# Attention values of a key step in one piece after the second score-and-unit pair, or in two pieces after the first and the third

## What was changed

`values` gets a second argument, `part`. Part 0 does queries 0 to 255 of the chunk after the pair h = 0, part 1 does queries 256 to 511 after the pair h = 2; before, all queries were done after the pair h = 1. Each part waits for the same probabilities as the whole did. The wait for the copied bank now stands ahead of part 0, the count of finished values behind part 1. In a diagonal block only the queries from column a on are done; with a at 256 or 384 part 0 is empty.

```diff
--- before.py
+++ after.py
@@ -1485,22 +1485,28 @@
                 by_columns(bank[SCORE_BANKS[n % 3]][:, a:CHUNK], k_rows[u][0:ROWS + LEVELS, h, kb * P:(kb + 1) * P],
                            q_rows[u][0:ROWS + LEVELS, qc, h, a:CHUNK], True, True).then_inc(scores_ready, 1)
 
-            def values(s):
+            def values(s, part):
+
                 k, kb = STEPS[s]
                 g, qc = divmod(k, QC)
-                u, a = g % 2, max(kb - TILES * qc, 0) * P
+                a = max(kb - TILES * qc, 0) * P
+                u, a, b = g % 2, max(a, part * CHUNK // 2), (part + 1) * CHUNK // 2
+                if a >= b:
+                    return
                 if s in DIAGONAL_NO:
                     pe.wait_ge(probs_masked, DIAGONAL_NO[s] + 1)
                 else:
                     pe.wait_ge(probs_ready, (s + 1) * HG)
-                if s == FIRSTS[k]:
+                if s == FIRSTS[k] and part == 0:
                     pe.wait_ge(v_loaded[u][qc], 16 * (g // 2 + 1))
                     wait(pe, acc_copied, k)
                 for h in range(HG):
-                    ins = nc.tensor.matmul(psum[32 * h:32 * h + VW, ACC_BANK, a:CHUNK],
-                                           v_in[u][:, kb, h * VW:(h + 1) * VW], probs[s % NPROBS][:, h, a:CHUNK],
-                                           start=s == FIRSTS[k], stop=s == FIRSTS[k] + SIZES[k] - 1)
-                ins.then_inc(values_done, 1)
+                    ins = nc.tensor.matmul(psum[32 * h:32 * h + VW, ACC_BANK, a:b],
+                                           v_in[u][:, kb, h * VW:(h + 1) * VW], probs[s % NPROBS][:, h, a:b],
+                                           start=s == FIRSTS[k] and part == 0,
+                                           stop=s == FIRSTS[k] + SIZES[k] - 1 and part == 1)
+                if part == 1:
+                    ins.then_inc(values_done, 1)
 
             def turn_acc(k):
                 pe.wait_ge(acc_copied, k + 1)
@@ -1624,8 +1630,8 @@
                         scores(p, h)
                     for n in share(units, h, HG):
                         unit(n)
-                    if h == 1 and 0 <= p - 2 < NS:
-                        values(p - 2)
+                    if h in (0, 2) and 0 <= p - 2 < NS:
+                        values(p - 2, h // 2)
                 items(p)
```

## The program it belongs to

```python
q, k, v = heads(layernorm(x) @ Wq), heads(... @ Wk), heads(... @ Wv)
scores = where(causal, q @ k.T, -inf)
attn = softmax(scores / sqrt(256))
x = x + (attn @ v) @ Wo + bo
x = x + mx_quantized(layernorm(x)) @ mx_quantized(weight).T + bias
```

## Baseline

| what | before |
| --- | --- |
| median of three runs | 2031.51 us (2026.51 to 2033.82) |
| profiled execution, its own time | 2027.43 us |
| its span | 2025.7 us |
| TensorE (PE) busy | 1878.4 us, 93% |
| VectorE (DVE) busy | 1706.3 us, 84% |
| ScalarE (ACT) busy | 1342.0 us, 66% |
| GpSimd (POOL) busy | 811.1 us, 40% |
| chain that ended last | PE 56%, DVE 27%, ACT 3% |

### Its profile

One profiled execution on the slowest core, in us unless ns is written; L12 is line 12 of the kernel. 1 busy time (PEld: TensorE's weight loads), 2 busy tenths in 40 slices (PEclk: granted clock), 3 DMA queues, 4 the chain that ended last, 5 costly groups with the idle time before them and its releaser, 6 DMA issues.

```text
span 2025.7 us, 72471 instructions
## 1 busy us (share of the span) xinstructions
PE 1878.4 (93%) x30309; PEld 823.9 (41%) x30309; DVE 1706.3 (84%) x4358; ACT 1342.0 (66%) x2817; POOL 811.1 (40%) x1123
## 2 busy tenths in 40 slices
PE   6799899898999999999999999999999999999994
PEld 2334344343344343534334344434443444444432
DVE  4798897878997979797898979797799899999975
ACT  5357666676776767676676766667666676777660
POOL 4323324231344545454243646444345444211232
PEclk9899999999999999999999999999999999999987
DMA  5442231413132251612414161340613221140000
GB/s 161 124 105 83 60 88 37 116 53 96 41 95 76 72 125 44 142 53 64 114 47 117 38 158 54 79 111 19 161 49 88 68 71 51 39 100 27 11 33 22
DMA packets 173349, 156.51 MB, mean 77 GB/s; under 512 B 43224, under 2 KB 160734, under 8 KB 173022
## 3 DMA queue, kind: packets, MB, share of 16 engines
q1 hardware_dynamic: 173020, 151.88, 27.9%
HBM read 91.89 MB, written 57.02 MB: 74 GB/s over the span
## 4 chain that ended last, share of the span: by engine, by line
PE 56%; DVE 27%; SPq 6%; issue 5%; ACT 3%; POOL 2%; DMA 2%; POOLq 0%; DVEq 0%; ACTq 0%
PE psum L1459 39%; PE psum L1500 15%; DVE max_parts L1202 12%; DVE psum L1197 7%; SPq L677 5%; ACT probs L1015 2%; DVE max_parts L1197 1%; PE psum L1527 1%; ACT acc_sb L1024 1%; PE psum L1519 1%; DVE block_max L1331 1%; DMA qk_scratch<-shop 1%; DVE out_shop L1354 1%; DVE out_shop L1362 1%; DVE stats L1290 1%
## 5 line engine op out<-in xcount | busy, mean ns | idle before, releaser
L1015 ACT ACTIVATE probs<-psum 128x512 f32<-128x512 f32 (+3 forms) x2560 | 1209.9, 538 | 461.3 <-PE psum L1459 448.1
L1202 DVE TENSOR_REDUCE max_parts<-psum 128x1 f32<-128x512 f32 x1536 | 960.1, 682 | 97.8 <-PE psum L1459 93.5
L1459 PE MATMUL psum<-k_rows,q_rows 96*32 96x512 bf16 (+3 forms) x10240 | 851.6, 352 | 65.2 <-DVE max_parts L1197 31.8
L1459 PE MATMUL psum<-q_rows,k_rows 99*32 99x512 bf16 (+3 forms) x10240 | 892.6, 351 | 9.2 <-DMA q_rows<-max_rows 3.9
L1500 PE MATMUL psum<-probs,v_in 128*17 128x512 f32 (+3 forms) x5120 | 591.3, 535 | 15.8 <-ACT acc_sb L1024 15.1
L1197 DVE CUSTOM_DVE_ANT_0 psum<-psum,causal 128x128 f32<-128x128 f32 (+3 forms) x1024 | 475.4, 518 | 97.6 <-PE psum L1459 93.7
L1459 PEld LDWEIGHTS psum<-k_rows,q_rows 96*32 96x32 bf16 x10240 | 280.0, 97 | 475.1 <-DVE max_parts L1202 162.8
L1459 PEld LDWEIGHTS psum<-q_rows,k_rows 99*32 99x32 bf16 x10240 | 282.9, 96 | 402.0 <-ACT probs L1015 209.7
L843 POOL TENSOR_SCALAR_AFFINE_SELECT probs<-probs 128x512 f32<-128x512 f32 x256 | 165.2, 645 | 652.2 <-ACT probs L1015 651.9
L1500 PEld LDWEIGHTS psum<-probs,v_in 128*17 128x17 f32 x5120 | 143.0, 98 | 111.4 <-issue 33.9
L1197 DVE DVE_READ_ACCUMULATOR2_ANT max_parts<- 128x1 f32 x1024 | 145.1, 142 | 0.0
(11 more groups left out here) (157 smaller groups left out, 1205.2 us busy)
## 6 DMA issues: line engine op xcount, KB each, us to landing
q_rows<-qk_scratch SPq DMA_DIRECT2D x384, 64.0 KB, 2.7
k_rows<-qk_scratch SPq DMA_DIRECT2D x384, 64.0 KB, 2.6
qk_scratch<-shop SPq DMA_DIRECT2D x56, 384.0 KB, 3.4
sums_scratch<-acc_sb SPq DMA_DIRECT2D x48, 256.0 KB, 2.3
shop<-in_L_attn_x SPq DMA_DIRECT2D x19, 512.0 KB, 4.4
v_scratch<-shop SPq DMA_DIRECT2D x16, 544.0 KB, 4.3
v_in<-v_scratch SPq DMA_DIRECT2D x64, 136.0 KB, 2.9
out_shop<-in_L_attn_x SPq DMA_DIRECT2D x12, 512.0 KB, 8.7
```

The source lines that it names most:

```text
L1015: nc.scalar.activation(probs[s % NPROBS][:, h, a:CHUNK], bank[SCORE_BANKS[n % 3]][:, a:CHUNK], ACT.Exp, scale=SCALE).then_inc(probs_ready, 1)
L1202: nc.vector.tensor_reduce(max_parts[k % 2][:, first:first + heads, t % TILES, c], ring_bank(UNIT_USE[n])[:, 0:heads * width] .rearrange("p ...
L1459: ins = nc.tensor.matmul(out[r:r + COLUMNS], weights[:, r:r + COLUMNS], moving, start=start, stop=stop)
```

## Timing with the edit

The kernel now needs 0.71% more time.

The changed kernel took 2043.99 us in the median of six runs (2039.65 to 2048.74), the kernel before 2032.66 us beside it (2026.51 to 2036.31). The ratio is 1.0071, with a 95% interval of 1.0054 to 1.0087: slower by 11 to 18 us. The profiled execution has a span of 2041.8 us against 2025.7 us, 16.1 us more, at the same mean granted clock of 0.978.

What follows compares the result with a forecast made beforehand. TensorE was taken to bound the slots with items, VectorE nearly the others. 2031.5 - 22 (spacing) + 13 (bank's wait 12, masks 1) = 2022.5 us, predicted as 2023 us, 8 times in 10 between 1993 and 2050.

Steps and rivals of the forecast that it cites:

- The price of the bank's wait: First values at the 38 waits for the copied bank: each up to 0.4 us longer, 15 us, entered as +12 us.
- The gain of the even spacing: VectorE's idle time behind TensorE and short score waits shrink: about 22 us gained, 0.035 us in each of 640 steps.
- strongest way to the other side: VectorE's waits don't shrink, 63 chunk changes lose 0.4 us each: 2057, clipped to about 2048 us; slower overall given 0.28.
- Narrow pieces at no cost: Values on TensorE: matmuls cost by their width, so the 2560 or so extra ones are priced at nothing.
- The masks: GpSimd's masks have a slot of slack and cost 1 us or so.

## Review

### Why the prediction was wrong

TensorE's fixed order has, in each key step, four pairs of score and unit (a head's scores for ScalarE's exponential, and the same scores the other way round for VectorE's row maximum), the values (probabilities times v, all of a chunk's added up in one bank) and items (projections and transposes of other stages).

The main cause of the slowdown is that the first values of each chunk of 512 queries now stand one pair earlier in TensorE's order, while the copy of the accumulator bank that they need ends where it did. TensorE's idle time put down to that copy went from 15.1 to 31.5 us, and the span from 2025.7 to 2041.8 us. With those first key steps alone put back in one piece behind the second pair (64 of 640), the time was that of the kernel before, ratio 0.9998 (0.9987 to 1.0010). With those alone in two pieces it was 1.0061 (1.0040 to 1.0083), against 1.0071 (1.0054 to 1.0087) for the whole change.

**The price of the bank's wait: the mechanism right, the size near.** The prediction took up to 0.4 us more for each of the 38 waits of before, 15 us, of which a third might be hidden, and entered 12 us; 15 us less a third would have been 10. The kernel with only the first steps split is 12 us above the kernel before (8 to 17 us). The sum came out near with other terms: in the changed kernel the waits are 0.68 us long in the mean instead of 0.40, 0.28 us more and not 0.4, but 46 instead of 38, and their sum rose by 16.4 us. One change of chunk shows the mechanism: 0.66 us of standing still before, 0.98 us after, with 0.73 and 0.74 us from the start of the copy to the start of the values. The scores and units behind the values stand still with them: the next one starts at 1024.08 us, 1.4 us after the last unit had its columns through. The Trainium skill says in "TensorE: Matmul & The Clock Gate", part 2, "What happens when you issue a matmul", that matmuls stay in program order and only weight loads are pulled ahead. The trace agrees: in the 0.98 us ahead of the waiting values none of the scores and units that stand behind them starts.

**The gain of the even spacing: the step that failed.** The prediction took 22 us for it, 0.035 us in each of 640 steps, from a sixth of VectorE's 187 us of idle time behind TensorE and from shorter score waits. With 576 of 640 steps in pieces and the first steps whole in the old place, the time changed by 0 (-2.6 to +2.0 us). Two things cancel there. Both pieces directly behind one another in the old place, without the new spacing, took 3 to 8 us more than the kernel before; measured from there, the spacing gained some 6 us (2 to 9) by my estimate, from the ratios 1.0027 and 0.9998 of two kernels whose 64 first steps differ too. That is about a quarter of what the prediction took, and the pieces' own cost took it back. Without the 22 us the sum is 2031.5 + 13 = 2044.5 us, and 2043.99 us was measured. That they are so close is in part luck, as the measured loss is known to 11 to 18 us. The prediction had named this outcome as its strongest way to the other side: VectorE's waits don't shrink, and the changes of chunk lose their 0.4 us.

Why it is so little is a reading of the traces, not shown by a run. VectorE waited for a unit 237 times, 187 us in all. Laid over TensorE's timeline, each group counted from its start to the start of the next, only 12.7 us of them fall under a block of values; 24.0 us are start and tail, 34.2 us fall under items, and 116.5 us under scores and units. By this reading the ring of four banks that units are written to had bridged the block of 0.86 us nearly always. After the change 31.6 us of the 195 us fall under values: the idle time moved and did not shrink. The sum doesn't tell how much of the idle time under scores and units was left behind by a block of values just ahead of them, so the block may have caused more than the 12.7 us.

ScalarE was fed in smaller portions, as its waits show, first of before, then of after (line waited for: us in total, times, longest us):

```profile
ACT probs L1015 <- PE psum L1459: 448.1, 689, 6.2
```

```profile
ACT probs L1015 <- PE psum L1459: 417.0, 846, 10.2
```

31 us less idle, but in 846 waits instead of 689, and ScalarE's busy time rose by 37.8 us with exponentials as many and as long, since fewer of them overlap. So its idle time fell without more work done. ScalarE was 66% busy and held 3% of the chain that ended last. TensorE's gaps away from the first values are 273.4 us before and 270.6 us after.

**Narrow pieces at no cost: nearly right for TensorE's columns, missed for the whole.** The prediction priced "2560 or so" extra matmuls at nothing. In the program's count they are 2048, for the pieces of 512 steps with four heads, and in the profile's 4096. Eight of 256 columns take 0.43 us and sixteen 0.86 us, as eight of 512 do, to within a few ns. The Trainium skill gives about 60 cycles of overhead for each matmul in "TensorEngine Tiling (Array Packing)", section "Instruction Overhead", and says there that a matmul of 1 column has the latency of one of 60. The values here are 128 columns wide or more, and the trace shows no such overhead added to each, with the four heads in four column groups and the next weights loaded meanwhile. Yet both pieces directly behind one another in the old place took 1.0027 (1.0014 to 1.0040), 3 to 8 us. By my estimate the nanoseconds of the pieces are under 2 us of it; the cause of the rest is open.

**The masks: right.** The prediction gave the diagonal masks of GpSimd about 1 us. TensorE's idle time put down to them is 1.3 us in one wait after and was 0.5 us before. In the traces of the other kernels with pieces the longest such wait is 2.5 to 4.2 us.

**A gap is not paid in full.** The copy moved one exponential earlier took the gaps ahead of first values from 23.7 to 4.3 us in the kernel before, and the time fell by 7 to 15 us; in the changed kernel they fell from 41.2 to 14.1 us and the ratio to the kernel before from 1.0071 to 0.9974, about 20 us. In both, the other gaps rose by 8 to 11 us. In the change itself 17.5 us of gap cost 11 to 18 us.

### What to carry to other kernels

When work is moved forward in an engine's fixed order, look first at the waits that stand ahead of it and ask whether what they wait for moves too: here one wait in ten steps decided the outcome (1.0061 with only those steps changed), and moving its other side, the copy, by one instruction (0.9945) was worth more than any placing of the matmuls that was run. Do not take a share of a consumer's idle time as the gain of a new spacing before looking where it lies; lay the waits over the producer's timeline. Here 12.7 of 187 us lay under the block that was broken up, and the pieces earned nothing net.

### What was not expected of the hardware

With the values in two pieces directly behind one another, 9216 matmuls and weight loads instead of 5120 at the same columns cost 3 to 8 us (1.0014 to 1.0040), although in the timeline sixteen matmuls of 256 columns take the 0.86 us of eight with 512, to within a few ns, and the idle time put down to the bank's copy hardly changed (14.8 against 15.1 us). What most of it is stays open.
